# Reordering the first stage of a four-layer fused kernel on eight cores

**Profile.** The page is one execution under the profiler, slowest core; times in us unless marked ns, Lnnn a source line. Parts: engine busy times, 40 slices in busy tenths (PEclk is TensorE's granted clock), DMA queues, the critical chain, the costliest instruction groups (busy, mean ns, idle before and its releaser), DMA issues.

```text
span 58.1 us, 1001 instructions; the slowest of 8 cores (56.8 to 58.1 us)
## 1 busy us (share of the span) xinstructions
PE 48.8 (84%) x322; PEld 41.1 (71%) x322; DVE 45.8 (79%) x128; ACT 38.4 (66%) x74; POOL 24.6 (42%) x45
## 2 busy tenths in 40 slices
PE   2999999999999999999664668899995679996900
PEld 2999999979888588999424411899994638684600
DVE  1069966678999999977596988999999889999320
ACT  0846629567314979969717997899998798654000
POOL 4549804600995978145268340024029970000000
PEclk9999999999999999999997555555799999999999
DMA  0695999999999998999799998998420000000011
GB/s 0 177 158 84 290 267 275 314 293 306 339 336 344 327 313 277 363 214 157 130 214 235 322 322 277 339 293 333 192 85 17 0 0 0 0 0 0 0 39 51
DMA packets 2984, 11.15 MB, mean 192 GB/s; under 512 B 476, under 2 KB 1164, under 8 KB 2212
## 3 DMA queue, kind: packets, MB, share of 16 engines
q1 hardware_dynamic: 2692, 10.92, 66.1%
q10 hardware_dynamic: 288, 0.19, 1.2%
HBM read 10.97 MB, written 0.13 MB: 191 GB/s over the span
## 4 chain that ended last, share of the span: by engine, by line
PE 54%; DVE 32%; issue 4%; ACT 3%; POOL 1%
PE ps L952 12%; PE ps L972 11%; PE ps L910 10%; PE ps L1123 3%; DVE wg L664 3%; DVE st L649 3%; PE ps L1070 3%; DVE hid L825 2%; DVE hid L830 2%; DVE act L877 2%; DVE bn L818 2%; DVE z_t L810 2%; PE ps L936 2%; PE ps L1090 2%; PE ps L1097 2%
## 5 line engine op out<-in xcount | busy, mean ns | idle before, releaser
L910 PE MATMUL ps<-ones 128*128 128x128 f32 x70 | 12.7, 342 | 2.0 <-DVE ones L667 1.0
L910 PEld LDWEIGHTS ps<-ones 128*128 128x128 f32 x70 | 11.5, 247 | 2.4 <-ACT t_tok L535 1.2
L610 DVE TENSOR_TENSOR_SCAN back<-row,ps 128x255 f32<-128x255 f32 x16 | 10.2, 665 | 0.0
L349 POOL TENSOR_SCALAR raw<-raw,w_inv 128x1024 f32<-128x1024 f32 (+1 forms) x5 | 5.3, 1072 | 10.9 <-DVE w_inv L633 7.7
L952 PE MATMUL ps<-y,up_w 128*128 128x128 f32 (+1 forms) x52 | 7.1, 285 | 0.0
L972 PE MATMUL ps<-dn_w,h 128*128 128x256 f32 (+1 forms) x26 | 6.5, 394 | 0.0
L952 PEld LDWEIGHTS ps<-y,up_w 128*128 128x128 f32 (+1 forms) x52 | 6.1, 186 | 0.5 <-issue 0.2
L606 DVE TENSOR_TENSOR_SCAN mix<-ps,row 128x128 f32<-128x128 f32 x16 | 5.7, 403 | 0.0
L972 PEld LDWEIGHTS ps<-dn_w,h 128*128 128x128 f32 (+1 forms) x26 | 4.6, 189 | 1.2 <-issue 0.7
L446 ACT ACTIVATE w_abs_out<-raw 128x1024 bf16<-128x1024 f32 (+1 forms) x5 | 4.8, 963 | 0.7 <-ACT w_abs_out L446 0.4
L322 POOL TENSOR_SCALAR bonus<-bonus 128x256 f32<-128x256 f32 x3 | 2.5, 848 | 5.7 <-DVE comb L732 3.3
(11 more groups left out here) (175 smaller groups left out, 113.0 us busy)
## 6 DMA issues: line engine op xcount, KB each, us to landing
raw<-in_l_w SPq DMA_DIRECT2D x2, 1024.0 KB, 15.0
gate_raw<-in_w_gate SPq DMA_DIRECT2D x2, 1024.0 KB, 28.7
rows<-in_rows_in SPq DMA_DIRECT2D x1, 1024.0 KB, 24.9
lin_raw<-in_w_lin SPq DMA_DIRECT2D x1, 1024.0 KB, 31.3
up_w<-in_w_up SPq DMA_DIRECT2D x1, 688.0 KB, 7.8
dn_w<-in_w_dn SPq DMA_DIRECT2D x1, 640.0 KB, 9.7
up_w<-in_w_up SPq DMA_DIRECT2D x1, 512.0 KB, 9.1
dn_w<-in_w_dn SPq DMA_DIRECT2D x1, 512.0 KB, 11.1
```

Source lines behind the costliest of these rows:

```text
L349: nc.gpsimd.tensor_scalar(raw[i][:, part], raw[i][:, part], w_inv[:, i:i + 1], ROUND, ALU.mult, ALU.add).then_inc(w_round, 1)
L610: return nc.vector.tensor_tensor_scan(back[:, BACK_OF[l], c, k, 0:T - 1][:, ::-1], row[:, c, k, 1:T][:, ::-1], decay(l, c, T - 1), 0.0, AL ...
L910: nc.tensor.matmul(ps[:, bank, 0:P], ones[:], ones[:], start=True, stop=True)
```

**Old kernel.**

| measure | value |
|---|---|
| median of 3 runs | 60.18 us (59.61 to 60.22) |
| the profiled execution's own time | 59.88 us |
| span of its slowest core (core 1) | 58.1 us |
| spans of all cores | 56.8 to 58.1 us |
| PE busy | 48.8 us (84% of the span) |
| DVE busy | 45.8 us (79%) |
| ACT busy | 38.4 us (66%) |
| POOL busy | 24.6 us (42%) |

**Computes.**

```python
def _bi_wkv(r, k, v, w, u, time_emb):
    tf = sigmoid(sum(time_emb, axis=-1))
    decay = exp(-exp(w)) * (0.5 + 0.5 * tf)
    ek = exp(minimum(k, 30.0))
    ekv = ek * v
    nf, df = forward scans  (a = a * decay + ekv_t,  b = b * decay + ek_t)
    nb, db = the same scans in reverse
    euk = exp(minimum(u + k, 30.0))
    num = nf + nb - ekv + euk * v
    den = df + db - ek + euk
    base = sigmoid(r) * (num / maximum(den, 1e-08))
    return base * (0.8 + 0.2 * tf)
```

**Change tried.** All of it lies in the first stage, but for one line near the end of layer 0. VectorE runs the four forward scans first, then the two backward scans of the denominator, then the two of the numerator, and only then `den_log`. The clamp of the later keys (`k_min_rest`) goes from VectorE to GpSimd, after the first product with k. Layer 0's bonus is made by ScalarE as exp(k + u) straight from k, in place of a shift and clamp on VectorE ahead of the exponential, and capped on GpSimd afterwards. The products of x on TensorE stand one before the numerator's bonus products and one between the two last products of the numerator. The load of x is issued behind the load of ScalarE's table. One warm product is gone, `wide_gamma` comes later on GpSimd, and ScalarE's sum of the absolute values of weight piece 1 comes behind the load of the GELU table.

```diff
 # GpSimd
+            def cap_rest():
+                pool.wait_ge(ld_rest, 16)
+                nc.gpsimd.tensor_scalar(k_min_rest[:], k_rest[:], LIMIT, LOWEST, ALU.min, ALU.max).then_inc(k_min_r, 1)
             def cap_bonus(l):
-                pool.wait_ge(bonus_exp, 1 + CH * l)
-                nc.gpsimd.tensor_scalar(bonus[:, l, :, 0], bonus[:, l, :, 0], CEILING, None, ALU.min).then_inc(
+                pool.wait_ge(bonus_exp, CH * (l + 1))
+                nc.gpsimd.tensor_scalar(bonus[:, l, :, 0], bonus[:, l, :, 0], CEILING, 0.0, ALU.min,
+                                        ALU.max).then_inc(
...
-            pool.wait_ge(ld_heads, 16)
-            for c in range(CH):
-                nc.gpsimd.tensor_scalar(wide_gamma[:, c], idf, gamma[:, c:c + 1], None, ALU.mult).then_inc(gamma_done, 1)
             row_kv(0, k_own[:])
+            cap_rest()
+            cap_bonus(0)
             row_kv(1, k_rest[:])
             bonus_kv(0)
+            pool.wait_ge(ld_heads, 16)
+            for c in range(CH):
+                nc.gpsimd.tensor_scalar(wide_gamma[:, c], idf, gamma[:, c:c + 1], None, ALU.mult).then_inc(gamma_done, 1)
             cap_bonus(1)
             bonus_kv(1)
 # ScalarE
             nc.scalar.dma_start(heads[:], heads_in).then_inc(ld_heads, 16)
+            tables_of(LN_EXP)
             nc.scalar.dma_start(x_ch[:], x_in).then_inc(ld_x, 16)
-            tables_of(LN_EXP)
             act_e.wait_ge(ld_heads, 16)
-            link(nc.scalar.activation(dec0[:, 0], wu[:, 0], ACT.Exp))
+            nc.scalar.activation(dec0[:, 0], wu[:, 0], ACT.Exp).then_inc(act_step, 1)
+            act_e.wait_ge(cond_sum, 1)
+            nc.scalar.activation(tf[:, 1:2], tf[:, 0:1], ACT.Exp, scale=-1.0).then_inc(exps, 1)
...
             act_e.wait_ge(memset_done, 1)
             nc.scalar.activation(dec0[:, 1], dec0[:, 0], ACT.Exp, scale=-1.0, bias=half[:, 3:4]).then_inc(exps, 1)
-            act_e.wait_ge(cond_sum, 1)
-            nc.scalar.activation(tf[:, 1:2], tf[:, 0:1], ACT.Exp, scale=-1.0).then_inc(exps, 1)
             act_e.wait_ge(k_min, 1)
             nc.scalar.activation(row[:, :, 0, 0:TOK], k_min_own[:], ACT.Exp).then_inc(ek_ready, 1)
-            act_e.wait_ge(k_min, 2)
+            bonus_of(0)
+            act_e.wait_ge(k_min_r, 1)
             nc.scalar.activation(row[:, :, 0, TOK:], k_min_rest[:], ACT.Exp).then_inc(ek_ready, 1)
-            act_e.wait_ge(shifted, CH)
-            nc.scalar.activation(bonus[:, 0, :, 0], bonus[:, 0, :, 0], ACT.Exp).then_inc(bonus_exp, 1)
             act_e.wait_ge(ld_x, 16)
...
             tables_of(LN_EXP)
-            weights_abs(1)
             act_e.wait_ge(den_sum, 2)
             recip(mix[:, 1:3, :, 0], mix[:, 1:3, :, 0])
             tables_of(GELU)
+            weights_abs(1)
 # VectorE
-            shift(0, 0)
-            shift(0, 1)
-            dve.wait_ge(exps, 2)
+            dve.wait_ge(exps, 1)
             link(nc.vector.tensor_scalar(tf[:, 2:3], tf[:, 1:2], 1.0, None, ALU.add))
             link(nc.vector.reciprocal(tf[:, 3:4], tf[:, 2:3]))
+            dve.wait_ge(exps, 2)
...
-            dve.wait_ge(ld_rest, 16)
-            nc.vector.tensor_scalar(k_min_rest[:], k_rest[:], LIMIT, None, ALU.min).then_inc(k_min, 1)
...
-            dve.wait_ge(ek_ready, 2)
-            for c in range(CH):
-                back_of(0, c, 0).then_inc(back0_done, 1)
             dve.wait_ge(kv_ready, 1)
             scan_forward(0, 1)
+            dve.wait_ge(ek_ready, 2)
+            for c in range(CH):
+                back_of(0, c, 0).then_inc(back0_done, 1)
             dve.wait_ge(kv_ready, 2)
-            back_of(0, 0, 1).then_inc(back0_done, 1)
+            for c in range(CH):
+                back_of(0, c, 1).then_inc(back0_done, 1)
+            dve.wait_ge(den0_log, 1)
+            dve.wait_ge(tanh0, 1)
+            nc.vector.scalar_tensor_tensor(den_log[:], den0_ps, LN_FLOOR, t0[:].rearrange("p (c t) -> p c t", c=CH),
+                                           ALU.max, ALU.add).then_inc(den0_cap, 1)
...
-            nc.vector.scalar_tensor_tensor(den_log[:], den0_ps, LN_FLOOR, t0[:].rearrange("p (c t) -> p c t", c=CH),
-                                           ALU.max, ALU.add).then_inc(den0_cap, 1)
-            back_of(0, 1, 1).then_inc(back0_done, 1)
 # TensorE
-            for signal, value, count in ((ones_set, 1, 9), (decays, 1, 2), (ek_ready, 1, 1)):
+            for signal, value, count in ((ones_set, 1, 9), (decays, 1, 2)):
...
+            for c in range(CH):
+                pe.wait_ge(forward, CH + c + 1)
+                nc.tensor.matmul(num0_ps[:, c], idf, mix[:, 0, c, 1], start=True, stop=False)
+            pe.wait_ge(bonus_cap, 1)
...
-            pe.wait_ge(ld_x, 16)
-            for c in range(CH):
-                nc.tensor.matmul(down_ps, xT[:, c * TOK:(c + 1) * TOK],
-                                 wide[:, CH - 1 - c:2 * CH - 1 - c].rearrange("p a n -> p (a n)"), start=(c == 0),
-                                 stop=False)
+            keep_x(0)
             pe.wait_ge(bonus_v, 1)
             for c in range(CH):
-                nc.tensor.matmul(num0_ps[:, c], idf, bonus[:, 0, c, 1], start=True, stop=False)
-            for c in range(CH):
-                pe.wait_ge(forward, CH + c + 1)
-                nc.tensor.matmul(num0_ps[:, c], idf, mix[:, 0, c, 1], start=False, stop=False)
-            for c in range(CH):
+                nc.tensor.matmul(num0_ps[:, c], idf, bonus[:, 0, c, 1], start=False, stop=False)
+            for c in range(CH):
+                if c:
+                    keep_x(c)
                 pe.wait_ge(back0_done, CH + c + 1)
```

More of the change, by code:

```diff
@@ L63 @@
 E8MAX = 240.0
+LOWEST = -3.0e38
 QMAX = 127.0
@@ L228, in build @@
         cond_sum, exps, decays, out_scale = (sem(n) for n in ("cond_sum", "exps", "decays", "out_scale"))
[L229 to L232, removed]
+        k_min, k_min_r, ek_ready, kv_ready, ones_set, memset_done = (
+            sem(n) for n in ("k_min", "k_min_r", "ek_ready", "kv_ready", "ones_set", "memset_done"))
+        bonus_exp, bonus_cap, bonus_v, back0_done, den0, den0_log, den0_cap, recip0, num0 = (
+            sem(n) for n in ("bonus_exp", "bonus_cap", "bonus_v", "back0_done", "den0", "den0_log",
                              "den0_cap", "recip0", "num0"))
@@ L320, in cap_bonus @@
             def cap_bonus(l):
-                pool.wait_ge(bonus_exp, 1 + CH * l)
-                nc.gpsimd.tensor_scalar(bonus[:, l, :, 0], bonus[:, l, :, 0], CEILING, None, ALU.min).then_inc(
+                pool.wait_ge(bonus_exp, CH * (l + 1))
+                nc.gpsimd.tensor_scalar(bonus[:, l, :, 0], bonus[:, l, :, 0], CEILING, 0.0, ALU.min,
+                                        ALU.max).then_inc(
                     bonus_cap, 1)
             def bonus_kv(l):
[L326 to L329, removed]
+                pool.wait_ge(bonus_cap, l + 1)
                 nc.gpsimd.tensor_tensor(bonus[:, l, :, 1], bonus[:, l, :, 0], k_own[:], ALU.mult).then_inc(bonus_v, 1)
             def add_bonus(l, k, scans):
-                pool.wait_ge(bonus_cap, l)
+                pool.wait_ge(forward, scans)
                 if k:
                     pool.wait_ge(bonus_v, l + 1)
-                pool.wait_ge(forward, scans)
+                else:
+                    pool.wait_ge(bonus_cap, l + 1)
                 nc.gpsimd.tensor_tensor(mix[:, l, :, k], mix[:, l, :, k], bonus[:, l, :, k], ALU.add).then_inc(
@@ L369, in _ @@
             nc.gpsimd.memset(hid[:, HID:HID + 1], (HID * L2_EPS) ** 0.5).then_inc(memset_done, 1)
+            row_kv(0, k_own[:])
+            cap_rest()
+            cap_bonus(0)
+            row_kv(1, k_rest[:])
+            bonus_kv(0)
             pool.wait_ge(ld_heads, 16)
@@ L372, in _ @@
                 nc.gpsimd.tensor_scalar(wide_gamma[:, c], idf, gamma[:, c:c + 1], None, ALU.mult).then_inc(gamma_done, 1)
-            row_kv(0, k_own[:])
-            row_kv(1, k_rest[:])
-            bonus_kv(0)
             cap_bonus(1)
@@ L475, in _ @@
             nc.scalar.dma_start(heads[:], heads_in).then_inc(ld_heads, 16)
+            tables_of(LN_EXP)
             nc.scalar.dma_start(x_ch[:], x_in).then_inc(ld_x, 16)
-            tables_of(LN_EXP)
             act_e.wait_ge(ld_heads, 16)
-            link(nc.scalar.activation(dec0[:, 0], wu[:, 0], ACT.Exp))
+            nc.scalar.activation(dec0[:, 0], wu[:, 0], ACT.Exp).then_inc(act_step, 1)
+            act_e.wait_ge(cond_sum, 1)
+            nc.scalar.activation(tf[:, 1:2], tf[:, 0:1], ACT.Exp, scale=-1.0).then_inc(exps, 1)
+            n_step[0] += 1
+            act_e.wait_ge(act_step, n_step[0])
             act_e.wait_ge(memset_done, 1)
             nc.scalar.activation(dec0[:, 1], dec0[:, 0], ACT.Exp, scale=-1.0, bias=half[:, 3:4]).then_inc(exps, 1)
-            act_e.wait_ge(cond_sum, 1)
-            nc.scalar.activation(tf[:, 1:2], tf[:, 0:1], ACT.Exp, scale=-1.0).then_inc(exps, 1)
             act_e.wait_ge(k_min, 1)
```

(45 more changed lines are left out.)

**Estimate beforehand.** The prediction took the first stage's `y0` on VectorE to set the end: 0.3 us gained there, including 0.1 from earlier loads, less 0.1 for the absolute sum, gives -0.2 us. It forecast 60.0 us, range 59.4 to 60.7.

**Outcome.** Faster: a run takes 1.1% less time than it did.

The changed kernel took 59.27 us (median; 59.16 to 59.45), against 60.20 us for the kernel before (59.61 to 60.43). The ratio is 0.9887 with a 95% interval of 0.9847 to 0.9928, so the change makes the kernel about 1.1% faster, some 0.7 us. Ratios, and averages over several executions, leave out those in which one half of the chip ran slower.

What follows compares the result with a forecast made beforehand.

Steps and rivals of the forecast that it cites:

- within 1% as the likeliest case: Whole kernel: time within 1% of the kernel before, chance 0.62; faster by over 1% 0.23, slower by over 1% 0.15.
- The first multiply of `y0` sets the end, shift for shift: First stage, VectorE: everything ends in `y0`, started at 10.39; its shift should shift the end by about as much.
- The clamp of the later keys costs about 0.8 us on GpSimd, like the cap: First stage, GpSimd: the clamp, priced like the cap at about 0.8 us, ends near 6.25.
- The backward scans start about 1 us later than before: First stage, VectorE: the denominator's backward scans start at 6.75 instead of 5.76, ending at 8.0; the numerator's at 9.25.
- `y0` gains 0.2 us, 0.1 more by earlier loads: First stage: `y0` near 10.2, about 0.2 us gained; 0.1 more if first loads land sooner without x beside them.
- The absolute sum costs up to 0.1 us in its new place: ScalarE, behind the table load ahead of the tanh: ScalarE comes free at about 25.45, a loss of 0 to 0.1.
- The strongest way to the other side, x issued 1.7 us later: First stage: late x holds up the denominator's logarithm; with GpSimd's clamp slower than priced, `y0` 0.7 late, 60.9 us.

**Why the prediction was right in its direction and too small.**

The forecast was 60.0 us with 59.4 to 60.7, a gain of 0.2 us, and within 1% as the likeliest case. Measured were 59.27 us and a ratio of 0.9887 (0.9847 to 0.9928): faster, by 1.1%. That median lies 0.13 below the range; the ratio applied to the 60.18 us of before gives 59.5, inside it.

The main cause of the measured gain is one that the forecast did not have: the change makes GpSimd's program two instructions longer, 67 for 65 in the trace, and that shortens the end of the kernel by 0.35 us. At the end GpSimd gathers all engines and releases them; between these two instructions lay 0.43 us in the kernel before and 0.08 in the changed one, on every core. With two idle memsets added to GpSimd in the kernel before, and nothing else, the gap was 0.08 and the kernel took 59.64 against 60.36 us (ratio 0.987, interval 0.978 to 0.996), though the first stage gained nothing there. With two memsets moved off GpSimd in the changed kernel the gap was 0.43 again and the ratio 0.9986 (0.9936 to 1.0036). The rest comes from the first stage, and its size is less sure, between 0.1 and 0.35 us: 0.7 less 0.35 leaves 0.35, and the changed kernel with the long end brought back keeps 0.1 us of the gain, with an interval of -0.2 to 0.4. The average over all cores and executions is steadier than the slowest core: 57.86 us for the kernel before, 57.43 with the two idle memsets, a gain of 0.43, and 57.67 for the changed kernel with the long end, a gain of 0.19 (the gains to about 0.1 and 0.15). By this measure the end gives some two thirds of the gain and the first stage about what was forecast for it. The old scan order put back into the changed kernel cost 0.45 us. That kernel kept the short end and yet only 0.2 us of the gain (ratio 0.9962), less than the end gives, so by these figures the clamp on GpSimd without the new order gained nothing.

Step by step:

- *The first multiply of `y0` sets the end, shift for shift.* Right. On the cores whose mean granted clock was near 0.91, VectorE's last add came 43.3 us behind the routing's maximum (VectorE's one MAX8 instruction, behind `y0`) before and after. On those with 0.937 to 0.940 the same stretch was shorter by 0.22 to 0.26, in both kernels; that, and no part of the change, is most of the 0.25 by which the last add of the slowest core moved.
- *The clamp of the later keys costs about 0.8 us on GpSimd, like the cap.* Wrong: it took 0.40. The cap in the kernel before had one operation (0.85); clamp and cap in the change have two, min and max, and take less. With one operation put back the kernel took 59.74 us, against 59.97 for the kernel before beside it (ratio 0.9941 in place of 0.9887). This is the term that was mis-sized in the first stage.
- *The backward scans start about 1 us later than before.* Right in kind and too large by 0.3: they start 2.95 us behind the clamp of the own keys instead of 2.28 where the load is in time. Where the later keys land late, both kernels start them some 0.9 us behind the clamp.
- *`y0` gains 0.2 us, 0.1 more by earlier loads.* Right as an average and not core by core, which is partly luck. Behind the clamp of the own keys `y0` came 6.64 us before and 6.47 after, averaged over the cores, 0.17 sooner. On core 1, whose rows the forecast used, it came 0.6 sooner (6.91 and 6.31), as its early products on TensorE had kept TensorE late; on the core where nothing had been late before, it came 0.15 later (6.16 before; 6.31 is the usual value after), as the scans start later. The stretch from the later keys' clamp to `y0` fell from 4.77 us or more to 4.25, as the four backward scans run as one block and TensorE no longer comes last. The start of that stretch moved back by 0.67 where the load is in time. The slowest core gained only 0.05, because its later keys landed late. The loads did not land sooner: the clamp of the own keys started at 3.19 on average over the cores before and at 3.29 after.
- *The absolute sum costs up to 0.1 us in its new place.* It cost nothing: the tanh stands 15.00 us behind `y0` on all cores before and 15.03 on seven of eight after, and the 0.03 is there too in the kernel before with the new scan order alone. With the sum back in its old place the changed kernel took 59.23 us, against 59.93 for the kernel before beside it.
- *The strongest way to the other side, x issued 1.7 us later.* It did not happen. The load of x was issued at 1.20 us, beside the table load that stands ahead of it, and at 1.16 before. With x as before the changed kernel took 59.47 us, against 59.97 for the kernel before beside it.
- *Nothing was forecast for the end of the kernel.* This is the step that failed most. On the page of the kernel before, two loads of instructions on DMA queue q14 stood inside the span; the third came 0.69 us behind GpSimd's release.

Why two instructions matter is argued, not shown: GpSimd's stream seems to reach the border of a block between gather and release with 65 instructions in the trace, and ahead of the gather, where GpSimd waits anyway, with 67. In the kernels with 67 one more load of 8,192 bytes falls some 15 to 18 us ahead of the release, while GpSimd still has work to do. No run places the border by itself, for instance with one instruction more or four. The Trainium skill, "Runtime: NRT & Kernel Launch", section "Instruction fetch mechanics", says that an engine refills its instructions in blocks of 16 KiB and that crossing a border is mostly hidden. The trace agrees that instructions come in blocks, and on queue q8 in the size (16,384 bytes); q14 moves 8,192 at a time. If the reading above is right, the crossing at the final gather was not hidden and cost 0.35 us.

**What to carry to other kernels.**

When a change adds or removes instructions, compare the stretch behind the last arithmetic of the two traces before giving the whole difference to the part that was rewritten: here two memsets without any use shortened the end by 0.35 us, more than the rewritten first stage gave by the average over the cores. Scans that need only early data gave nothing when moved forward while a clamp that waits for late data stood ahead of them on the same engine (ratio 1.0005); with that clamp on another engine the same order was worth 0.45 us. And a cost taken from a neighbouring instruction holds only for the same form: min alone took 0.85 us, min and max 0.40.

**What the runs showed of the hardware.**

- GpSimd's clamp and cap of 128 x 256 float32 elements took 0.84 to 0.85 us with one operation and 0.40 with two, in all eleven kernels.
- ScalarE's issue of a DMA was not held up by the table load ahead of it in its program: x's load was issued at 1.20, 0.03 behind the start of a table load of 1.28 us.
- VectorE's clamp of the later keys (one operation, 128 x 256 float32) and GpSimd's product with k held each other up. Where the clamp started first, it took 0.29 us, and the product, started 0.04 to 0.05 later, 0.83 in place of 0.73. Where the product was running and had over 0.1 us to go, the clamp ended about 0.15 us behind the product's end: on cores 6 and 7 of the kernel with one product less it took 0.87 and 0.84 us, and on six cores of the kernel before with two memsets more 0.47 to 0.85. The Trainium skill, "GPSIMD Engine Reference", section "Specifications", says that GpSimd shares its SBUF interfaces with VectorE, and these cores agree. With its clamp on GpSimd the changed kernel has no such meeting.
- TensorE's early products of ones took 0.234 us an instruction and later sums 0.11. The view gives a granted clock of 1.00 for both stretches, but the trace has no record of the clock before the rate doubles: on core 1 of the kernel before the first record, 1.00, the level of 2.4 GHz, starts at 7.18 us, where the rate changes, and so it is on all eight cores, between 4.4 and 7.2 us. The twofold time before it is that of the level of 1.2 GHz. In the kernel before `y0` followed this moment on the cores whose later keys were in time: 6.16 us behind the clamp of the own keys where it came at 4.5, 6.91 where it came at 7.2. The Trainium skill, "TensorE: Matmul & The Clock Gate", section "The HAM clock gate (the "warmup" mystery)", says that this moment varies from run to run, by 0.5 us either way; here it varies by 2.8 us between the cores of one execution. What it is worth for the time stayed below the interval (ratio 0.9993 without the product).
